# Gate logits carried as extra columns of the V and output matmuls, LN2 sums on ScalarE, and a selection moved right behind the last output matmul, in a convolution-attention block with eight experts

## The chip, the cores and the metric

One NeuronCore of a Trainium2 chip runs the whole block. The metric is the device time of one execution, in microseconds. The engines are named as the profile names them: PE is TensorE (matmuls; PEld its weight loads), DVE is VectorE, ACT is ScalarE, POOL is GpSimd, SP is SyncE, which here only issues transfers. Each engine takes its own instructions in the order in which they are written, and waits on semaphores.

## The reference

```python
# x: 8 images of 16 x 16 pixels, 256 channels
x = x + attention(layernorm(x, eps=1e-6))         # Wq, Wk, Wv, Wo: 256 x 256, with biases
# attention: q, k, v; softmax over the pixels of the same row (scores minus squared distance / (2 sigma^2)),
# softmax over the pixels of the same column likewise; (row part + column part) @ Wo.T + bo
t = x.reshape(2048 tokens, 256)
n = layernorm(t, eps=1e-5)
scores = n @ gate_w.T                              # 8 experts
probs = softmax(scores); top-2 weights, renormalized
expert e: (silu(n @ w1[e].T) * (n @ w3[e].T)) @ w2[e].T      # 256 -> 1024 -> 256
out = t + sum over the two selected experts of weight * expert(n)
```

All data are fp32. A fp32 product is made of three fp32r matmuls over high and low parts (`mm3`), so each matrix that enters one is split into `_hi` (rounded, written by ACT) and `_lo` (the rest, written by DVE or POOL).

## The kernel before

**Phase 1** handles an image (256 tokens, two blocks `m` of 128 rows) per step, with a software pipeline over four images. `phase1` calls `step(i, par, lags)` of each engine for i = 0 to 10; in step i the engines do, for image i (NOW): normalized input xn, its transposes `norm_t`, `xnT_hi` (ACT `norm_hi`) and `xnT_lo` (DVE `norm_lo`), Q and V; for image i-1 (LAST): the scores S, the maxima and `s_neg`, the exps, `p_col`, its transposes into bank 5 and `pT_hi`; for image i-2 (OLD): `pT_lo`, the output matmuls O and the sum into `x_sb`; for image i-3 (OLDEST): LN2 and the gate logits. Wo is folded into the V weights during setup (`vo_hi`, `vo_lo`), so O already is the block's output. One extra column of V (`cq`) carries a row constant of the scores.

The order per engine, within a step, is that of the code:

- PE: `norm_t(i)`, S(i-1), O(i-2), transposes of xn2(i-3), Q(i), V(i), `gate(i)`, transposes of `p_col` (i-1).
- ACT: `norm_hi(i)`, four exps with accumulators (i-1), copy of xn2T, `qT_hi`, `v_hi`, copy of the logits, `pT_hi`.
- DVE: `pT_lo`, `norm_lo(i)`, four maxima (L821, L824), TOP (L831), `s_neg` (L834), `x_sb` (L843), bn_stats and bn_aggr of LN2 (L731, L734), reciprocal of the sums (L856), ratio, `p_col` (L862), `qT_lo` (L869), `cq` (L874), `v_lo` (L875). In steps 1 and 2 `rest_moments` (LN1 statistics of later images) stands behind `s_neg`.
- POOL: xn of image i (two operations), `x_sb` plus the bias `bo_bc` (i-1), rstd of later images in steps 1 to 3, then rstd and xn2 of image i-3 (two operations).
- SP: stores xn2 (to `normed_tokens`, from which the expert tiles gather) and the block's output.

Beside the last steps the first expert's weights are transposed on PE (`first_t`) and split (`first_hi` on ACT, `first_lo` on DVE): 12 units of 512 columns; units 0 to 7 are w1 and w3, 8 to 11 are w2.

**Selection** (DVE L898 to L907) needs the logits of all images. It is followed by counts on PE, by slot numbers, by one-hot tables in four quarters (L947 to L951), by the table matmuls, `slot_row`, the gates' tables (`gates1h`, L962) and the first gather of token rows by POOL.

**Phase 2** runs 36 tiles of 128 slots, sorted by expert: `up` (w1 and w3), silu on ACT, `hid` on DVE, `hidden_t` on PE, `hT_hi`, `hT_lo`, `down`, `weighted` on DVE and a scatter by POOL. In the first three tiles of each expert the next expert's weights are prepared, four units a tile: `prep_unit` (a DVE transpose into one of four buffers wT), ACT's high part, POOL's low part (L384). POOL issues the gather of a tile's tokens ahead of its low parts.

Of the kernel before, what the change touches and what calls it, by code (L numbers as in the profile page):

```python
# [30 lines left out]
VC = D + 2  # L31
# [18 lines left out]
WARM_NORM = 6  # L50
# [49 lines left out]
def build(nc, x, Wq, bq, Wk, bk, Wv, bv, Wo, bo, sigma, gate_w, w1, w2, w3, out):  # L100
# [4 lines left out]
    with ctx:  # L105
# [22 lines left out]
        logits = sb("logits", [P, TT, E])  # L128
# [31 lines left out]
        woT = sb1("woT", [P, KC, D])  # L160
        bq_bc = sb1("bq_bc", [P, KC, P])
        bv_bc = sb1("bv_bc", [P, KC, P])
        bq_col = sb1("bq_col", [P, KC])
# [6 lines left out]
        v_hi = [sb1(f"v_hi{n}", [P, M2, VC], F32R) for n in range(2)]  # L170
        v_lo = [sb1(f"v_lo{n}", [P, M2, VC], F32R) for n in range(2)]
        gate_sb = sb1("gate_sb", [E, D])
        gateT = sb1("gateT", [P, KC, E])
# [20 lines left out]
        st2 = sb1("st2", [P, M2, 6])  # L194
        mv2 = [sb1(f"mv2_{n}", [P, M2, 2]) for n in range(2)]
        ve2 = sb1("ve2", [P, M2])
        rstd2 = sb1("rstd2", [P, M2])
# [14 lines left out]
        xn2T = sb1("xn2T", [P, KC, IMG])  # L212
# [6 lines left out]
        def sbr(name, shape, dt=F32):  # L219
# [15 lines left out]
        behind = sbr("behind", [P, TT])  # L235
        exp2 = sbr("exp2", [P, TT])
# [36 lines left out]
         p_exp, p_ready, p_t, pt_hi, pt_lo, o_mm, xb_ready, x2_ready, ln2_stats, xn2_ready, xn2_t, xn2T_ready,  # L273
         g_mm) = map(sem, (
             "ln1_stats", "xn_ready", "xn_t", "x_hi", "x_lo", "q_mm", "q_hi", "q_lo", "v_mm", "v_hi_ready",
             "v_lo_ready", "s_mm", "smax_ready", "p_exp", "p_ready", "p_t", "pt_hi", "pt_lo", "o_mm", "xb_ready",
             "x2_ready", "ln2_stats", "xn2_ready", "xn2_t", "xn2T_ready", "g_mm"))
        gate_ready, gw_ready, entry_ready, gates1h_ready, gates_mm, rows_ready = map(sem, (
            "gate_ready", "gw_ready", "entry_ready", "gates1h_ready", "gates_mm", "rows_ready"))
# [18 lines left out]
        XT, Q, V, S, PT, O, G = bank[0], bank[1], bank[2:4], bank[4], bank[5], bank[6], bank[7]  # L298

        FT, RK, TB, GB = bank[0:4], PT, S, O  # L300
# [69 lines left out]
        def prep_dst(u, w13, w2T):  # L370

            if u >= 8:
                return w2T[:, 2 * (u - 8):2 * (u - 8) + 2, :].rearrange("p c d -> p (c d)")
            which, k, h = u // 4, u // 2 % 2, u % 2
            return w13[:, k, 2 * h:2 * h + 2, which, :]

# [63 lines left out]
        def _(pool):  # L440
# [15 lines left out]
            def rstd1_of(tiles):  # L456
                ch.link(nc.gpsimd.tensor_scalar(ve1[:, tiles], mv1[:, tiles, 1], 1e-6, None, ALU.add))
                ch.link(nc.gpsimd.tensor_tensor(rstd1[:, tiles], ve1[:, tiles], half[:, tiles], ALU.pow))

            def step(i, par, lags):  # L460
# [9 lines left out]
                if lags & LAST:  # L470
                    if lags == NOW | LAST:
                        pool.wait_ge(bias_summed, 1)
                    view = x_sb[:, rows2(i - 1), :]
                    nc.gpsimd.tensor_tensor(view, view, bo_bc[:].unsqueeze(1).broadcast_to([P, M2, D]),
                                            ALU.add).then_inc(xb_ready, 1)
                if lags == NOW | LAST:
# [5 lines left out]
                                            pattern=[[W, P // W], [0, W]], channel_multiplier=-1).then_inc(bias_ready, 1)  # L482
                if lags == NOW | LAST:
                    pool.wait_ge(ln1_stats, 2)
                    rstd1_of(rest_part(0))
                if lags == NOW | LAST | OLD:
                    pool.wait_ge(ln1_stats, 3)
                    rstd1_of(rest_part(1))
                if lags & START:
                    pool.wait_ge(ln1_stats, 4)  # L490
                    rstd1_of(rest_part(2))
                if lags & OLDEST:
                    pool.wait_ge(ln2_stats, i - 2)
                    apart(pool)
                    ch.link(nc.gpsimd.tensor_scalar(ve2[:], mv2[1 - par][:, :, 1], 1e-5, None, ALU.add))
                    rstd = nc.gpsimd.tensor_tensor(rstd2[:], ve2[:], half[:, 0:M2], ALU.pow)
                if lags == OLDEST:
                    rstd.then_inc(last_rstd, 1)
                elif lags & OLDEST:
                    ch.link(rstd)  # L500

                    pool.wait_ge(xn2_stored[1 - par], (i + par - 2) * 8)

                    apart(pool)
                    ch.link(nc.gpsimd.tensor_tensor(xn2[1 - par][:], x_sb[:, rows2(i - 3), :],
                                                    mv2[1 - par][:, :, 0:1].broadcast_to([P, M2, D]), ALU.subtract))
                    nc.gpsimd.tensor_tensor(xn2[1 - par][:], xn2[1 - par][:], rstd2[:].unsqueeze(2).broadcast_to([P, M2, D]),
                                            ALU.mult).then_inc(xn2_ready, 1)
# [26 lines left out]

            pool.wait_ge(gw_ready, 1)
# [52 lines left out]
        def _(act):  # L589
# [9 lines left out]
            nc.scalar.activation(woT[:], bank[0][:].rearrange("p (c f) -> p c f", c=KC), ACT.Copy).then_inc(woT_ready, 1)  # L599
            act.wait_ge(setup_t, 2)  # L600
            nc.scalar.activation(gateT[:], bank[1][:, 0:KC * E].rearrange("p (c e) -> p c e", c=KC), ACT.Copy)
# [6 lines left out]
            norm_hi(0, 0)  # L608
            act.wait_ge(setup_mm, 3)
            for c in range(KC):  # L610
                nc.scalar.activation(vo_hi[:, c, 0:D + 1], bank[4 + c][:, 0:D + 1], ACT.Copy).then_inc(setup_hi, 1)

            def xn2_copy(i):

                act.wait_ge(xn2_t, i - 2)
# [720 lines left out]
```

## Time and profile before

| | |
|---|---|
| median of 3 runs | 490.84 us (490.53 to 492.31) |
| the profiled execution | 491.6 us, its span from first to last instruction 489.8 us |
| mean granted TensorE clock | 0.963 of 2.4 GHz |
| busy in the span | PE 454.9 us, DVE 294.4, ACT 209.0, POOL 275.8 |
| phase 1 | to about 96 us |
| selection to the first expert matmul | 103.96 to 125.57 us |

In a row of a timeline the columns are: start in us, duration in us, engine, source line, operation, output and inputs with shapes, and how many instructions were merged; in brackets the idle time ahead of it and what ended it. Instructions of one engine overlap a little, so the pace is read from start to start.

### The profile page before, as it was taken

To read this page: it belongs to the slowest core of one execution; us is meant where nothing else is said; L and a number is where in the kernel's file an instruction comes from. 1 tells how busy PE (TensorE), PEld (TensorE's weight loads), DVE (VectorE), ACT (ScalarE), POOL (GpSimd) and SP (SyncE) were. 2 spreads that over 40 slices of the span, in tenths; PEclk is the share of its full clock that TensorE was granted. 3 is DMA by queue.
4 is the path that set the end of the run, shared out by engine and by line. 5 is a ranking of instruction groups with operands and counts; after the bars stand their busy time and mean duration, and the time that the engine had idled before them with its cause. 6 is when DMAs were issued, how large, how long until landed. Compare 5 with 4: busy or idle time off the path is not lost.

```text
span 489.8 us, 10074 instructions
## 1 busy us (share of the span) xinstructions
PE 454.9 (93%) x2895; PEld 400.3 (82%) x2896; DVE 294.4 (60%) x820; ACT 209.0 (43%) x560; POOL 275.8 (56%) x321
## 2 busy tenths in 40 slices
PE   5997999878899999999999999999999999999990
PEld 4997999766788888888878888888888888888870
DVE  4599999679765565566446645664764466444430
ACT  1244655550355455355345534553553355323320
POOL 8186775202467478478527852885687268623221
PEclk9699999859999999999999999999999999999996
DMA  7801121296087179367516841684575111111211
GB/s 235 313 1 47 65 80 51 75 177 121 23 146 149 33 119 166 60 109 132 105 21 107 137 99 21 107 148 88 97 117 118 32 20 28 32 29 24 31 21 11
DMA packets 81288, 42.77 MB, mean 87 GB/s; under 512 B 60808, under 2 KB 79120, under 8 KB 81008
## 3 DMA queue, kind: packets, MB, share of 16 engines
q1 hardware_dynamic: 73728, 32.64, 31.0%
q0 software_dynamic: 7088, 9.84, 11.9%
q8 instruction: 10, 0.16, 0.1%
q14 instruction: 14, 0.11, 0.1%
q10 hardware_dynamic: 448, 0.01, 0.1%
HBM read 33.30 MB, written 9.18 MB: 87 GB/s over the span
## 4 chain that ended last, share of the span: by engine, by line
PE 75%; DVE 16%; issue 3%; DMA 2%; ACT 1%; POOL 1%; SPq 0%; DVEq 0%; POOLq 0%
PE bank L1047 66%; PE bank L1044 10%; DMA wo_sb<-in_L_conv_Wo_dram 2%; DVE st L731 2%; DVE x_sb L843 1%; DVE s_col L821 1%; DVE qT_lo L869 1%; DVE p_col L862 1%; DVE v_lo L875 1%; DVE pT_lo L801 1%; DVE gates1h L962 1%; DVE bank L831 1%; DVE p_ratio L858 1%; DVE xnT_lo L769 1%; DVE lanes1h L947 1%
## 5 line engine op out<-in xcount | busy, mean ns | idle before, releaser
L1047 PE MATMUL bank<-w_hi,xgT_hi 128*128 128x512 f32 x288 | 122.8, 426 | 4.1 <-issue 4.0
L1047 PE MATMUL bank<-w_lo,xgT_hi 128*128 128x512 f32 x288 | 114.0, 396 | 0.0
L1047 PE MATMUL bank<-w_hi,xgT_lo 128*128 128x512 f32 x288 | 113.4, 394 | 0.0
L979 DVE TENSOR_TENSOR hid<-bank,gated 128x256 f32<-128x256 f32 x144 | 60.1, 418 | 79.8 <-ACT gated L691 79.7
L691 ACT ACTIVATE gated<-bank 128x256 f32<-128x256 f32 x144 | 55.4, 385 | 114.1 <-PE bank L1047 113.9
L983 DVE TENSOR_TENSOR hT_lo<-bank,hT_hi 128x256 fp32r<-128x256 f32 x144 | 59.8, 415 | 66.9 <-ACT hT_hi L695 66.9
L569 POOL DMA_INDIRECT out_dram<-y_sb,scatter_idx x36 | 58.0, 1612 | 74.5 <-DVE y_sb L990 56.3
L1047 PE MATMUL bank<-w2T_hi,hT_hi 128*128 128x256 f32 x288 | 87.0, 302 | 0.9 <-DVE hT_lo L983 0.9
L695 ACT ACTIVATE hT_hi<-bank 128x256 fp32r<-128x256 f32 x144 | 55.0, 382 | 75.4 <-PE bank L1044 75.4
L384 POOL TENSOR_TENSOR w_lo<-wT,w_hi 128x512 fp32r<-128x512 f32 x56 | 78.4, 1714 | 11.1 <-ACT w_hi L673 11.1
L1047 PE MATMUL bank<-w2T_lo,hT_hi 128*128 128x256 f32 x288 | 81.0, 281 | 0.0
L1047 PE MATMUL bank<-w2T_hi,hT_lo 128*128 128x256 f32 x288 | 80.9, 281 | 0.0
L1047 PEld LDWEIGHTS bank<-w_hi,xgT_lo 128*128 128x128 f32 x288 | 54.0, 188 | 12.7
L1047 PEld LDWEIGHTS bank<-w_hi,xgT_hi 128*128 128x128 f32 x288 | 54.4, 189 | 11.3 <-issue 6.0
L1004 DVE STREAM_TRANSPOSE wT<-raw 128x512 f32<-128x512 f32 x84 | 56.7, 695 | 9.8 <-issue 9.0
L1047 PEld LDWEIGHTS bank<-w_lo,xgT_hi 128*128 128x128 f32 x288 | 54.6, 190 | 4.7
L1047 PEld LDWEIGHTS bank<-w2T_hi,hT_hi 128*128 128x128 f32 x288 | 54.7, 190 | 2.7 <-DVE hT_lo L983 1.2
L1044 PE MATMUL bank<-ident,hid 128*128 128x128 f32 x288 | 54.9, 272 | 1.2 <-DVE hid L979 1.2
L1047 PEld LDWEIGHTS bank<-w2T_lo,hT_hi 128*128 128x128 f32 x288 | 54.7, 190 | 1.5
L1047 PEld LDWEIGHTS bank<-w2T_hi,hT_lo 128*128 128x128 f32 x288 | 54.5, 189 | 0.0
L553 POOL DMA_INDIRECT xg<-normed_tokens,gather_idx x36 | 36.5, 1015 | 29.0 <-POOL gather_idx L557 29.0
L1044 PEld LDWEIGHTS bank<-ident,hid 128*128 128x128 f32 x288 | 38.9, 140 | 16.2 <-DVE hid L979 2.0
(215 smaller groups left out, 730.7 us busy)
## 6 DMA issues: line engine op xcount, KB each, us to landing
raw<-in_L_ffn_w_dram SPq DMA_DIRECT2D x84, 256.0 KB, 5.0
raw<-in_L_ffn_w_dram SPq DMA_DIRECT2D x3, 1024.0 KB, 13.4
out_dram<-x_sb SPq DMA_DIRECT2D x8, 256.0 KB, 2.1
normed_tokens<-xn SPq DMA_DIRECT2D x8, 256.0 KB, 2.1
x_sb<-in_x_dram SPq DMA_DIRECT2D x2, 512.0 KB, 5.5
x_sb<-in_x_dram SPq DMA_DIRECT2D x1, 1024.0 KB, 10.9
xg<-normed_tokens,gather_idx POOLq DMA_INDIRECT x36, 2.8
out_dram<-y_sb,scatter_idx POOLq DMA_INDIRECT x36, 3.9
```

The lines of the kernel that those rows point to most:

```text
L384: ns.tensor_tensor(prep_dst(u, w13_lo[par], w2T_lo[par]), prep_src(u, banks), prep_dst(u, w13_hi[par], w2T_hi[par]).bitcast(F32), ALU.subt ...
L553: pool.indirect_dma_start(out=xg[:], out_offset=None, in_=xn2_dram, in_offset=bass.IndirectOffsetOnAxis(ap=idx, axis=0)).then_inc(gathered ...
L569: pool.indirect_dma_start(out=out, out_offset=bass.IndirectOffsetOnAxis(ap=scatter_idx[:, 0:1], axis=0), in_=y_sb[:], in_offset=None, comp ...
L691: nc.scalar.activation(gated[q % 2][:], UP[q % 2][:, 0:QW], ACT.Silu).then_inc(silu_ready, 1)
L695: nc.scalar.activation(hT_hi[q][:], HT[q % 2][:, 0:QW].rearrange("p (c t) -> p c t", c=QC), ACT.Copy).then_inc(hT_hi_ready, 1)
L731: ins = nc.vector.bn_stats(st[:, t, :], src(t))
L769: nc.vector.tensor_tensor(xnT_lo[par][:], XT[:].rearrange("p (c t) -> p c t", c=KC), xnT_hi[par][:].bitcast(F32), ALU.subtract).then_inc(x ...
L979: nc.vector.tensor_tensor(hid[q % 2][:], UP[q % 2][:, QW:2 * QW], gated[q % 2][:], ALU.mult).then_inc(hid_ready, 1)
L983: nc.vector.tensor_tensor(hT_lo[q][:], HT[q % 2][:, 0:QW].rearrange("p (c t) -> p c t", c=QC), hT_hi[q][:].bitcast(F32), ALU.subtract).the ...
L1004: nc.vector.transpose(dst, src).then_inc(prep_t, 1)
L1044: return nc.tensor.transpose(ps, src, ident[0:n, 0:n])
L1047: return nc.tensor.matmul(ps, lhsT, rhs, start=start, stop=stop)
```

## The change

The gate's weights are centred (each row less its mean), so that the gate can be applied to tokens that are not normalized, and scaled by rstd afterwards. Eight columns with the centred gate ride in the V matmul (of xn, scaled back by `std1`) and nine columns (eight logits and the mean) are folded through Wo into V, so that they come out of O beside the 256 channels. The xn2 transposes, the gate matmuls and their copies go. O lies in two banks. LN2's variance comes from Square activations of ACT with an accumulator; bn_stats goes. `cq` moves from DVE to ACT. A gate bias is made by six small matmuls in step 1. The logits need no rstd, so the selection starts behind the last O; LN2 of the last image follows it. The first expert's splits are reordered (`ORDER`) and the last four are spread over its first tile, and three of that tile's units for the next expert move to its end.

```diff
 # ACT
+            act.wait_ge(u_mm, 1)
+            nc.scalar.activation(woT[:, :, D:D + NG], bank[1][:, BG:BG + KC * NG].rearrange("p (c e) -> p c e", c=KC), ACT.Copy).then_inc(u_ready, 1)
...
+            def square(i):
+                act.wait_ge(x2_ready, i + 1)
...
+                    last = nc.scalar.activation(squares[:, m, :], x_sb[:, t, :], ACT.Square, bias=logits[:, t, E:NG], scale=-1.0,
+                                                accum_out=sq2[:, t:t + 1])
+                last.then_inc(squared, 1)
...
                     for m in range(M2):
-                        last = nc.scalar.activation(v_hi[par][:, m, :], V[m][:, 0:VC], ACT.Copy)
+                        t = i * M2 + m
+                        nc.scalar.activation(cq[:, m, :], V[m][:, CQ:CQ + 1], ACT.Identity, bias=bqk[:])
+                        nc.scalar.activation(logits[:, t, 0:E], V[m][:, XC:XC + E], ACT.Copy, scale=std1[:, t:t + 1])
+                        last = nc.scalar.activation(v_hi[par][:, m, :], V[m][:, 0:VO], ACT.Copy)
                     last.then_inc(v_hi_ready, 1)
-                if lags & OLDEST and (lags & NOW or not lags & LAST):
-                    gate_copy(i, par)
                 if lags & LAST:
                     act.wait_ge(p_t, i)
                     nc.scalar.activation(pT_hi[:], PT[:].rearrange("p (c t) -> p c t", c=M2), ACT.Copy).then_inc(pt_hi, 1)
...
+                if lags & OLD and lags & NOW:
+                    square(i - 2)
...
+            square(B - 1)
+            act.wait_ge(last_rstd, 1)
...
 # DVE, the step
                     ch.link(ins)
                     dve.wait_ge(v_lo_ready, i)
+                    if lags == NOW | LAST:
+                        dve.wait_ge(g_bias_mm, 1)
+                        nc.vector.tensor_copy(bias_g[:], bank[6][:, BG:BG + NG]).then_inc(g_bias_ready, 1)
...
-                if lags & OLD:
-                    dve.wait_ge(o_mm, i - 1)
-                    dve.wait_ge(xb_ready, i - 1)
...
-                    moments(range(M2), lambda m: x_sb[:, bass.ds((i - 2) * M2 + m, 1), :].rearrange("p t d -> p (t d)"),
-                            st2, mv2[par], ln2_stats)
-                if lags == OLD | OLDEST:
+                if lags & OLD and (lags & NOW or lags & LAST):
+                    expert_logits(i - 2)
+                    joined(i - 2)
+                elif lags & OLD:
                     first_lo(3, 4)
+                    expert_logits(i - 2)
...
 # DVE, behind the scan
+            joined(B - 1)
...
+                if h == TABLE_STEP:
+                    dve.wait_ge(e_exp, 1)
+                    ch.link(nc.vector.tensor_scalar(gw_sum[:], exp2[:], 1.0, None, ALU.add))
...
+            first_lo(4, 5)
             dve.wait_ge(table_mm, 1)
...
-            first_lo(8, 10)
+            first_lo(5, 8)
...
 # DVE, the end of a tile
                 hidden_lo(j, 3)
+                if first:
+                    unit()
+                    unit()
+                    unit()
...
 # PE
-            keep_warm(WARM_NORM)
...
+            def gate_bias():
+                pe.wait_ge(bo_ready, 1)
+                pe.wait_ge(bias_summed, 1)
+                for n in range(3 * KC):
...
                     ins.then_inc(v_mm, 1)
-                if lags & OLDEST and (lags & NOW or not lags & LAST):
-                    gate(i, par)
                 if lags == NOW | LAST:
-                    keep_warm(WARM_FILL)
+                    gate_bias()
...
+            first_t(8, 10)
             tokens(0)
-            keep_hot(HOT_SPLIT)
+            pe.wait_ge(prep_lo, 6)
+            keep_hot(HOT_SPLIT, 1)
...
 # POOL, the step
+                if lags & LAST:
+                    if lags == NOW | LAST:
+                        pool.wait_ge(bias_summed, 1)
+                    if lags == NOW | LAST:
+                        pool.wait_ge(g_bias_ready, 1)
+                        mean_of(slice(0, 2 * M2))
+                    pool.wait_ge(v_hi_ready, i)
...
+                    view = x_sb[:, rows2(i - 1), :]
+                    nc.gpsimd.tensor_tensor(view, view, bo_bc[:].unsqueeze(1).broadcast_to([P, M2, D]),
+                                            ALU.add).then_inc(xb_ready, 1)
                 if lags == NOW | LAST:
                     pool.wait_ge(ln1_stats, 2)
                     rstd1_of(rest_part(0))
+                    mean_of(rest_part(0))
```

`rstd1_of` also makes `std1`, one more small POOL operation. In the first tile PE runs `first_t(10, 11)` and `first_t(11, 12)` behind its first two `up` groups, ACT and DVE the matching splits between their operations, and each `down` waits for its own w2 unit.

## Rows read from the trace of the kernel before

**Rows 1.** Timeline of DVE in one step, 41 to 51 us
```profile
44.65 0.68 DVE L769 TENSOR_TENSOR xnT_lo<-bank,xnT_hi 128x512 fp32r<-128x512 f32 x1
...
46.47 0.34 DVE L831 TENSOR_SCALAR bank<-s_max,cq 128x2 f32<-128x2 f32 x2
...
48.12 0.75 DVE L731 BATCH_NORM_STATS2 st<-x_sb 128x6 f32<-128x256 f32 x2
...
49.19 0.15 DVE L856 RECIPROCAL p_inv<-p_sum 128x4 f32<-128x4 f32 x1
...
49.74 0.62 DVE L862 SCALAR_TENSOR_TENSOR p_col<-p_row,p_ratio,p_col 128x128 f32<-128x128 f32 x2
```

**Rows 2.** Timeline of ACT in the same step, 42 to 52 us
```profile
43.17 0.60 ACT L658 ACTIVATE pT_hi<-bank 128x512 fp32r<-128x512 f32 x1 [2.58 <-PE bank L1044]
43.67 0.59 ACT L606 ACTIVATE xnT_hi<-bank 128x512 fp32r<-128x512 f32 x1
47.23 0.51 ACT L631 ACTIVATE p_col<-s_col,s_neg 128x256 f32<-128x256 f32 x1 [2.97 <-DVE s_neg L834]
...
50.73 0.19 ACT L621 ACTIVATE logits<-bank 128x16 f32<-128x16 f32 x1
51.22 0.60 ACT L658 ACTIVATE pT_hi<-bank 128x512 fp32r<-128x512 f32 x1 [0.30 <-PE bank L1044]
```

**Rows 3.** Timeline of PE, 49 to 60 us: gate and p_col transposes
```profile
49.63 1.06 PE L1047 MATMUL bank<-gateT,xn2T 128*128 128x8 f32 x8
50.55 0.64 PE L1044 MATMUL bank<-ident,p_col 128*128 128x128 f32 x4
...
58.55 0.64 PE L1044 MATMUL bank<-ident,p_col 128*128 128x128 f32 x4
```

**Rows 4.** Timeline of DVE in step 1, 26 to 34 us
```profile
26.93 0.68 DVE L769 TENSOR_TENSOR xnT_lo<-bank,xnT_hi 128x512 fp32r<-128x512 f32 x1
...
28.80 0.35 DVE L831 TENSOR_SCALAR bank<-s_max,cq 128x2 f32<-128x2 f32 x2
...
31.46 0.18 DVE L856 RECIPROCAL p_inv<-p_sum 128x4 f32<-128x4 f32 x1
...
32.05 0.62 DVE L862 SCALAR_TENSOR_TENSOR p_col<-p_row,p_ratio,p_col 128x128 f32<-128x128 f32 x2
```

**Rows 5.** Timeline of PE in setup and step 1, 12 to 33 us
```profile
12.62 1.87 PE L1047 MATMUL bank<-bq_col,wk_sb 128*128 128x1 f32 x8
14.35 1.52 PE L1044 MATMUL bank<-ident 128*128 128x128 f32 x6
...
30.62 1.91 PE L1044 MATMUL bank<-ident 128*128 128x128 f32 x16
```

**Rows 6.** Timeline of POOL in step 1, 23 to 37 us
```profile
25.51 0.23 POOL L457 TENSOR_SCALAR ve<-mv 128x4 f32<-128x4 f32 x1
...
29.29 1.29 POOL L474 TENSOR_TENSOR x_sb<-x_sb,bo_bc 128x512 f32<-128x512 f32 x1
```

**Rows 7.** Timelines of DVE and PE behind the last image, 89 to 104 us
```profile
89.68 0.63 DVE L862 SCALAR_TENSOR_TENSOR p_col<-p_row,p_ratio,p_col 128x128 f32<-128x128 f32 x2
...
90.36 0.66 PE L1044 MATMUL bank<-ident,p_col 128*128 128x128 f32 x4 [1.49 <-DVE p_col L862]
...
103.96 0.29 DVE L898 TENSOR_REDUCE top<-logits 128x16 f32<-128x128 f32 x1 [1.59 <-ACT logits L621]
```

**Rows 8.** Windows: stretch and length, busy by engine, granted clock, DMA
```profile
92.00:95.30 3.30, 3.30 (x18) 3.30 (x17) 0.97 (x2) 1.72 (x4) 0.79 (x1) 0.50 0.25 84
```

**Rows 9.** Timelines of DVE, POOL and PE at the second tile, 135 to 143 us
```profile
136.82 1.30 DVE L1004 STREAM_TRANSPOSE wT<-raw 128x512 f32<-128x512 f32 x2
138.04 0.39 DVE L979 TENSOR_TENSOR hid<-bank,gated 128x256 f32<-128x256 f32 x1
...
139.34 0.38 PE L1044 MATMUL bank<-ident,hid 128*128 128x128 f32 x2
...
139.26 0.99 POOL L553 DMA_INDIRECT xg<-normed_tokens,gather_idx  x1 [0.79 <-POOL gather_idx L557]
```

More of the change, by code:

```diff
@@ L49 @@
 WARM_UP = 12
-WARM_NORM = 6
 WARM_FILL = 16
@@ L193, in build @@
         rstd1 = sb1("rstd1", [P, TT])
[L194 to L197, printed above, removed]
+        std1 = sb1("std1", [P, TT])
+        sq2 = sb1("sq2", [P, TT])
+        ve2 = sb1("ve2", [P, TT])
+        rstd2 = sb1("rstd2", [P, TT])
+        shift2 = sb1("shift2", [P, TT])
+        squares = sb1("squares", [P, M2, D])
         xn = [sb1(f"xn{n}", [P, M2, D]) for n in range(2)]
@@ L675, in _ @@
             phase1(act, step)
-            first_hi(8, UNITS)
-            act.wait_ge(second_ready, 1)
-            nc.scalar.activation(exp2[:], behind[:], ACT.Exp).then_inc(e_exp, 1)
+            square(B - 1)
+            act.wait_ge(last_rstd, 1)
+            act.wait_ge(xn2_stored[1], 16 * (B // 2))
+            for m in range(M2):
+                t = (B - 1) * M2 + m
+                last = nc.scalar.activation(xn2[1][:, m, :], x_sb[:, t, :], ACT.Identity, bias=shift2[:, t:t + 1], scale=rstd2[:, t:t + 1])
+            last.then_inc(xn2_ready, 1)
+            act.wait_ge(behind_ready, 1)
+            nc.scalar.activation(exp2[:], behind_s[:], ACT.Exp).then_inc(e_exp, 1)
             nc.scalar.activation(fetched[:, 1:2], ident[0:1, 0:1], ACT.Silu)
@@ L706, in tile @@
                 silu(j, 0)
-                unit()
-                unit()
+                if first:
+                    first_hi(10, 11)
+                else:
+                    unit()
+                    unit()
                 silu(j, 1)
                 hidden_hi(j, 0)
+                if first:
+                    first_hi(11, 12)
                 silu(j, 2)
@@ L718, in tile @@
                 unit()
+                if first:
+                    unit()
+                    unit()
+            first_hi(8, 10)
             tokens_hi(0)
@@ L1012, in unit @@
                         break
-                unit()
-                unit()
+                if first:
+                    first_lo(8, 9)
+                else:
+                    unit()
+                    unit()
                 hidden(j, 0)
-                if not first:
+                if first:
+                    first_lo(9, 10)
+                else:
                     weighted(j)
-                unit()
+                    unit()
                 hidden(j, 1)
                 hidden_lo(j, 0)
+                if first:
+                    first_lo(10, 11)
                 hidden(j, 2)
+                if first:
+                    first_lo(11, 12)
                 unit()
@@ L1028, in tile @@
                 hidden_lo(j, 3)
+                if first:
+                    unit()
+                    unit()
+                    unit()
             tokens_lo(0)
@@ L1095, in _ @@
             norm_t(0)
+            pe.wait_ge(gateT_ready, 1)
+            for ec in range(KC):
+                for fc in range(KC):
+                    ins = mm(bank[1][:, BG + ec * NG:BG + (ec + 1) * NG], wo_sb[:, fc, ec:D:KC], gateT[:, fc, :], *ends[fc])
+            ins.then_inc(u_mm, 1)
             pe.wait_ge(wv_in, 16)
@@ L1284, in tile @@
                 if nth == 0:
-                    pe.wait_ge(prep_lo, 10 if first else (e + 1) * UNITS)
+                    pe.wait_ge(prep_lo, 8 if first else (e + 1) * UNITS)
                 pe.wait_ge(xg_lo, j + 1)
@@ L1288, in tile @@
                 up(j, 0, 1, par)
-                if not first:
+                if first:
+                    first_t(10, 11)
+                else:
                     down(j - 1, NQ - 1, 1 - par if nth == 0 else par)
```

278 lines of the change are left out of this document (151 added, 127 removed).

## The prediction

> **What bounds the kernel now.** I read three things in order: the timeline of one repeated attention step, engine by engine; the timeline of the first steps; and the timeline from the last image to the second expert tile. In the repeated step the transposes of p_col start 8.00 us apart [rows 3], and VectorE and TensorE are both full: VectorE goes from p_col to p_col without a gap, TensorE has the gate matmuls right ahead of those transposes. ScalarE waits for both. So a step gets shorter only if whichever chain remains longest gets shorter, and not by the work taken away. From the end of p_col of image 7 (90.31) to the first instruction of the selection (103.96) lie 13.65 us [rows 7], and these are a plain chain of waits. From the second tile on the experts are TensorE's, one tile after the other, and the change leaves that loop alone. The profiled execution took 491.6 us for a span of 489.8; the median of the runs shown is 490.84, and I move all of these by the same sum.
>
> **The change part by part.**
>
> *Setup.* TensorE loses six warming transposes, 1.3 us at the pace it has there (1.52 with the drain of the last) [rows 5]. It gains two transposes of the bias (0.43) and four fp32 matmuls for the folded gate; four such with one column take 1.52 (from 12.62 to the six transposes' weights at 14.14, eight instructions) [rows 5]. The wider V-output product adds 0.1. Sum +0.8. Lower bound 0.1, if the clock rises earlier for the denser work; upper bound 1.8, if it rises later. The three VectorE operations on the gate weights sit ahead of the first statistics, which wait for x anyway; uncovered they would cost under 1 us, and the TensorE queue ahead of the first transposes hides that too.
>
> *Step 1, the new wait.* VectorE now waits for the gate bias matmuls between the maxima of image 0 and TOP. Those matmuls stand in TensorE's queue behind Q and V of image 1, which need xnT_lo of image 1, which VectorE makes just ahead of the maxima. First, xnT_lo: ScalarE does four small operations more (cq and logits) ahead of xnT_hi, 0.19 each by the old logits copy [rows 2], so it starts at about 27.5 and not 26.93 [rows 4]. It takes 0.68; Q and V take 3.0 (27.61 to 30.62) [rows 4, 5]; six gate-sized fp32 matmuls 1.4 (four take 0.92, 49.63 to 50.55 [rows 3]), 0.2 to drain, 0.2 for the copy out. TOP starts at 33.0, and not at 28.80: +4.2. Behind it wait s_neg, the exps, and p_col.
>
> *Step 1, POOL.* GpSimd waits for that copy too (the bias goes into the means), and behind it stand two small additions (0.25 each), the x_sb addition (1.3), and rstd and both halves of xn for image 2: 3.78 from ve to the x_sb behind xn (25.51 to 29.29) [rows 6], plus std1 and one more mean, 0.7. That ends at 39.3. TensorE alone would come to the xn transposes of image 2 at 33.0 + 2.66 (TOP to the reciprocal) + 1.21 (to the end of p_col) [rows 4] + 0.05 + 0.5 = 37.4. So POOL is late next, by 1.9: +6.1 in all. Step 2 returns 0.75: there the third part of the LN1 statistics already covers the exps, so the removed LN2 statistics (1.07, 48.12 to 49.19 [rows 1]) come off, less about 0.3 for the gate rows. Image 1's p_col ends 5.35 late, beside the setup.
>
> *Steps 2 to 7, the squares.* TensorE loses the xn2 transposes and the gate (0.92 [rows 3]) and VectorE the statistics (1.07 [rows 1]). But the two Squares stand in ScalarE's queue between pT_hi and the next xnT_hi, and behind xnT_hi wait xnT_lo, the maxima and everything else. Their nearest row is the 256-wide exp with its accumulator, 0.51 [rows 2]; two are 1.02. Lower bound 0.8 without most of the read-out. The new cycle: p_col to transposes 0.05 [rows 7]; to pT_hi 0.67 (50.55 to 51.22) [rows 2, 3]; to the next operation 0.50 (43.17 to 43.67) [rows 2]; squares 1.02; xnT_hi with its signal 0.62 [rows 2]; xnT_lo to TOP 1.82 [rows 1]; TOP to reciprocal 2.66, which is the exps' own time [rows 4]; to the end of p_col 1.17 [rows 1]. Sum 8.51, against 8.00. The squares of steps 2 to 6 stand ahead of an xnT_hi: five times 0.51 = +2.55. TensorE then idles 1.6 us per step. ScalarE's four small operations (0.76) fit into the removed copies (0.50 and 0.19) and the 0.30 that it idled ahead of pT_hi [rows 2]; at the upper bound of a 256-wide exp each they would not, and cost up to 1 us a step. POOL stays below 7.2 us a step, and SyncE's stores follow it with nothing behind them.
>
> The Trainium skill (ScalarE: Activation LUTs, What ACT_TABLE_LOAD costs) has every function at one speed per element and one fixed price for a pointer operand. An estimate from its figures is 0.40 for such a Square ahead of the read-out, where the exp row has 0.42; by the page the sum would fall by about 0.15.
>
> *Selection right behind O.* From the end of p_col of image 7: transposes and pT_hi 1.35, pT_lo 0.68, signals; O starts at 2.1 (the gate that stood ahead of it is gone). O runs at half clock, as it does now [rows 8]: twelve times 0.222 plus the drain, 2.8. Two gate rows with their chain 0.45. The selection starts 5.4 behind p_col, and not 13.65: -8.25. If O got the full clock, 1.2 more. The join, squares, rstd, xn2 and both stores of image 7 (some 7 us, an estimate by the prices above) run beside the counts and the one-hot tables, which cover them; uncovered they would hold up the first gather, by that much at most.
>
> *Behind the selection.* VectorE's join stands ahead of the counts (+0.3), three gate operations of 0.2 (a reciprocal starts the next in 0.22 [rows 4]) and one split unit stand in the table, a short chain is saved: +0.8. Then two units' transposes and ScalarE copies (0.49 and 0.50 each) stand ahead of the first tokens' copy: +1.1. In the first tile, eight more transposes (0.9), a removed wait of 1.2 for hid, and ScalarE held by a late unit ahead of hidden_hi (0.75): +0.4, between -0.7 and +0.8.
>
> *Second tile.* Three of the four next-expert transposes move to the end of the first tile's VectorE queue, 0.65 each [rows 9]. Behind them stands the second tile's hid, which now ends at 138.43 for a transpose at 139.34 [rows 9], 0.9 to spare. Two us late, and waiting once for a buffer, gives a stall of 1.3. POOL splits the same three units at 1.3 each and only then issues the second tile's gather (139.26 now [rows 9]), about 4 us late (three splits of 1.3). What the gather has to spare no row shows; with the stall of 1.3 it can cost 0 to 2.6 more, taken as 0.9. Together +2.2; lower bound zero.
>
> *Sum:* 0.8 + 5.35 + 2.55 - 8.25 + 0.8 + 1.1 + 0.4 + 2.2 = +4.95; with 4.9, a profiled execution of 496.5 and a median of **495.7**.
>
> **Rivals.**
> - *The gate bias does not hold step 1* (not slower): it would have to be done before the maxima end at about 29.4. Then 5.35 falls to 0.5: 490.9. The queues speak against it. Chance 0.08.
> - *The squares hide.* Without them the cycle above is 7.49, so five times 1.02 comes off: 490.6. It is not slower from where they cost the cycle under half of that. For it: ScalarE waits for others in every step, but at other places of it (0.30 ahead of pT_hi, the rest ahead of the exps). Chance 0.12.
> - *The second tile does not stall.* 493.5. For it: 0.9 is to spare, and TensorE's own waits in the first tile would hide part of it. Chance 0.15.
> - *The clock falls inside the steps.* TensorE's 1.49 us of idling ahead of the last p_col transposes was followed by 3.3 us at 1.2 GHz [rows 7, 8]; the changed steps idle 1.6 each. Each fall costs up to 1.65, of which the idle time covers some: 0 to 1.6 for each of six steps, taken as 5 in all, 500.7. Against it: four dense matmul groups fill the rest of each step. Chance 0.12. The Trainium skill (TensorE: Matmul & The Clock Gate, A second HAM failure mode: psum-queue depth-cycling) reports a kernel whose short idles between matmul groups made the clock oscillate; no row here shows that in the repeated steps.
>
> **How the numbers follow.** The forecast has 0.50, and 0.03 is left for a case not listed. About 0.5% (2.45 us) is what a measurement can tell from no change: faster is below 488.4, slower above 493.3. The forecast gives slower 0.44, same 0.06; the first rival same 0.05, faster 0.03; the second 0.08 and 0.04; the third slower 0.08, same 0.06, faster 0.01; the clock slower 0.12; the rest 0.01 each. Slower 0.65, same 0.26, faster 0.09. The low bounds together (setup 0.1, squares 0.8, no second-tile stall, first tile -0.7) reach 491, the rivals below that; the upper ones and the clock 501. I take 490.0 to 501.0.
>
> **What would show it.** Right: TOP of image 0 near 33 and waiting for TensorE; the xn transposes of image 2 released by POOL near 39; steps of 8.5 with xnT_lo released by xnT_hi, and xnT_hi starting a microsecond behind pT_hi; 5.4 us from the last p_col to the selection; the second tile's first hid transpose late. Wrong: steps of 7.7, or 5 us less in the first two steps. The prediction fails if the first steps cost much less than 5, since the tail gives back only what is worked out above.

## The result and the profile after

| | before | after |
|---|---|---|
| median of 4 runs each, us | 491.57 (490.53 to 493.91) | 505.41 (502.93 to 506.28) |
| ratio | | 1.0266, 95% interval 1.0220 to 1.0311 |
| profiled execution, its span, us | 491.6, 489.8 | 502.93, 501.2 |
| mean granted clock of it | 0.963 | 0.966 |

Slower, as forecast, but by 13.8 us where 4.9 were forecast, and above the range. The profiled execution is the fastest of the changed kernel's; the others had spans of 503.1 to 504.5 at mean clocks of 0.953 to 0.957. So the trace shows 11.4 of the 13.8 us. Cut at events that both traces have (start to start unless said otherwise; p_col is numbered by image):

| stretch | before | after | change | forecast |
|---|---|---|---|---|
| span's start to first matmul of Q | 22.22 | 23.98 | +1.76 | +0.8 |
| to p_col 0 | 9.83 | 13.82 | +3.99 | +4.2 |
| p_col 0 to 1 | 9.75 | 12.04 | +2.29 | +1.15 |
| p_col 1 to 3 | 15.95 | 18.31 | +2.36 | +1.02 |
| p_col 3 to 6 | 24.02 | 25.60 | +1.58 | +1.53 |
| p_col 6 to end of 7 | 8.54 | 8.41 | -0.13 | 0 |
| to the selection | 13.65 | 4.33 | -9.32 | -8.25 |
| selection, to its scan | 4.30 | 5.51 | +1.21 | 0 |
| scan to slot_row | 10.86 | 11.46 | +0.60 | +0.8 |
| to first token transposes | 5.00 | 6.54 | +1.54 | +1.1 |
| first tile, to the next ones | 9.89 | 9.43 | -0.46 | +0.4 |
| second tile | 9.48 | 14.91 | +5.43 | +2.2 |
| the rest | 346.31 | 346.86 | +0.55 | 0 |

Step 1 on VectorE and on TensorE, after (for [rows 4]; idle time in brackets):

```profile
34.48 0.17 DVE L900 COPY bias_g<-bank 128x9 f32<-128x9 f32 x1 [3.47 <-PE bank L1126]
34.57 0.34 DVE L903 TENSOR_SCALAR bank<-s_max,cq 128x2 f32<-128x2 f32 x2
...
37.80 0.61 DVE L928 SCALAR_TENSOR_TENSOR p_col<-p_row,p_ratio,p_col 128x128 f32<-128x128 f32 x2
```
```profile
38.47 1.12 PE L1123 MATMUL bank<-ident,p_col 128*128 128x128 f32 x4 [4.12 <-DVE p_col L928]
40.76 1.11 PE L1123 MATMUL bank<-ident,xn 128*128 128x128 f32 x4 [1.17 <-POOL xn L490]
41.52 0.56 PE L1126 MATMUL bank<-xnT_hi,qT_hi 128*128 128x256 f32 x1
41.88 0.41 PE L1126 MATMUL bank<-xnT_lo,qT_hi 128*128 128x256 f32 x1
```

VectorE waits 3.47 us for the gate's bias, then TensorE 4.12 for p_col 0 and 1.17 for GpSimd's xn of image 2: the two forecast waits. What was not in the sum: four transposes take 1.12 instead of 0.66 [rows 7], and a matmul of the scores 0.41 instead of 0.28. That is TensorE at half clock (1.2 of 2.4 GHz). The windows, after, with the granted clock third from the end, show it in two stretches (35 to 45 and 60 to 65 us), and not at the last O (for [rows 8]):

```profile
35.00:40.00 5.00, 1.12 (x4) 0.72 (x4) 4.58 (x19) 4.14 (x17) 4.50 (x9) 0.67 0.00 0
40.00:45.00 5.00, 4.24 (x25) 4.25 (x26) 2.10 (x7) 0.81 (x2) 4.67 (x8) 0.65 0.01 2
60.00:65.00 5.00, 5.00 (x32) 5.00 (x31) 3.72 (x15) 2.06 (x6) 3.66 (x5) 0.66 0.00 0
104.00:107.00 3.00, 2.94 (x22) 2.56 (x21) 2.26 (x7) 2.38 (x7) 1.55 (x3) 1.00 0.00 0
```

The same column in the setup, before and after:

```profile
20.00:22.00 2.00, 2.00 (x14) 1.80 (x12) 1.86 (x6) 0.66 (x2) 0.00 (x0) 0.93 0.84 324
```
```profile
20.00:22.00 2.00, 2.00 (x6) 1.51 (x5) 1.90 (x4) 0.00 (x0) 0.00 (x0) 0.50 0.94 370
```

A later step on ScalarE, after (for [rows 2]): the squares stand between pT_hi and xnT_hi.

```profile
78.04 0.60 ACT L694 ACTIVATE pT_hi<-bank 128x512 fp32r<-128x512 f32 x1
78.54 0.50 ACT L657 ACTIVATE squares<-x_sb,logits 128x256 f32<-128x256 f32 x1
...
79.03 0.50 ACT L657 ACTIVATE squares<-x_sb,logits 128x256 f32<-128x256 f32 x1
...
79.52 0.59 ACT L641 ACTIVATE xnT_hi<-bank 128x512 fp32r<-128x512 f32 x1
```

They cost 0.98 us, and the regular period is 8.53, for a forecast of 8.51; before it was 8.00 [rows 3].

The selection on VectorE and GpSimd beside it, after (for [rows 7]):

```profile
106.49 0.29 DVE L963 TENSOR_REDUCE top<-logits 128x16 f32<-128x128 f32 x1
106.81 0.72 DVE L964 TENSOR_TENSOR eq<-logits,top 128x128 f32<-128x128 f32 x1
107.56 1.08 DVE L965 TENSOR_TENSOR eq<-eq,rank_w 128x128 f32<-128x128 f32 x1
```
```profile
106.34 1.04 POOL L536 TENSOR_TENSOR xn<-x_sb,logits 128x512 f32<-128x512 f32 x1 [0.20 <-POOL rstd L528]
107.46 1.04 POOL L537 TENSOR_TENSOR xn<-xn,rstd 128x512 f32<-128x512 f32 x1
```

Two instructions that take 0.29 each elsewhere take 0.72 and 1.08. Each ends some 0.15 us behind the end of a GpSimd instruction that it overlaps (107.38, 108.50). The maximum at 106.49, which reads one tensor, keeps its 0.29 beside the first of these.

The second tile on TensorE and GpSimd, after (for [rows 9]):

```profile
140.59 0.38 PE L1126 MATMUL bank<-w2T_hi,hT_hi 128*128 128x256 f32 x1 [0.77 <-DVE hT_lo L1049]
...
147.14 0.44 PE L1123 MATMUL bank<-ident,hid 128*128 128x128 f32 x2 [1.16 <-DVE hid L1045]
...
154.34 0.50 PE L1123 MATMUL bank<-ident,xg 128*128 128x128 f32 x2 [2.85 <-DMA xg<-normed_tokens,gather_idx]
```
```profile
144.74 3.79 POOL L401 TENSOR_TENSOR w_lo<-wT,w_hi 128x512 fp32r<-128x512 f32 x3 [3.57 <-ACT w_hi L711]
148.46 0.20 POOL L589 COPY gather_idx<-slot_row 128x1 uint32 x1
149.45 0.99 POOL L585 DMA_INDIRECT xg<-normed_tokens,gather_idx  x1 [0.79 <-POOL gather_idx L589]
```

The gather is issued behind three splits, 10.2 us later than before [rows 9], while the tile itself begins only 5.4 later, and TensorE waits 2.85 us for it. It is late by the issue, and it also lands more slowly. The same gather from issue to landing (the last number, in us), before and after, with weight loads that SP issues beside it after:

```profile
xg<-normed_tokens,gather_idx POOLq DMA_INDIRECT x1, 2.8
```
```profile
xg<-normed_tokens,gather_idx POOLq DMA_INDIRECT x1, 4.8
```
```profile
150.48 4.26 SPq L432 DMA_DIRECT2D raw<-in_L_ffn_w_dram  x4
```

### The profile page after: what moved, and what is told of

It reads as the page before. It is cut to its first block, busy times and chain, and to the rows that moved or that the text cites. A ratio compares the mean times of both kernels' runs of the same rounds, so it can differ in the third digit from the quotient of the medians.

```text
span 501.2 us, 9930 instructions
## 1 busy us (share of the span) xinstructions
PE 446.1 (89%) x2799; PEld 390.6 (78%) x2800; DVE 290.2 (58%) x794; ACT 218.1 (44%) x613; POOL 281.2 (56%) x340
## 4 chain that ended last, share of the span: by engine, by line
PE 74%; DVE 10%; ACT 5%; DMA 4%; issue 3%; POOL 2%; SPq 0%; POOLq 0%; DVEq 0%; ACTq 0%
PE bank L1126 65%; PE bank L1123 10%; DMA wo_sb<-in_L_conv_Wo_dram 2%; ACT p_col L667 1%; DMA xg<-normed_tokens,slot_row 1%; DVE s_col L890 1%; DVE p_col L928 1%; DMA xg<-normed_tokens,gather_idx 1%; ACT p_row L669 1%; ACT squares L657 1%; POOL w_lo L401 1%; DVE lanes1h L1007 1%; DVE bank L903 0%; DVE p_ratio L924 0%; DVE s_row L893 0%
## 5 line engine op out<-in xcount | busy, mean ns | idle before, releaser
L1126 PEld LDWEIGHTS bank<-w_hi,xgT_hi 128*128 128x128 f32 x288 | 54.3, 189 | 11.4 <-issue 6.2
```

Source lines behind the costliest of these rows:

```text
L1126: return nc.tensor.matmul(ps, lhsT, rhs, start=start, stop=stop)
```

## Experiments

"This" below is the changed kernel unless another is named; ratios are to the kernel before.

**1. The gate's bias earlier.**

```diff
 # PE, step 1, behind the scores of image 0
+                if lags == NOW | LAST:
+                    gate_bias()
...
-                if lags == NOW | LAST:   # was behind V of image 1
-                    gate_bias()
```

> The changed kernel with one edit: TensorE computes the gate's bias in step 1 right behind the scores of image 0, ahead of Q and V of image 1, and not behind them. Theory (the wait for the gate's bias holds VectorE and GpSimd in step 1, and the idle time that it makes on TensorE brings the half clock of 38.5 to 43.4): the negated maxima of image 0 come some 4 us earlier, p_col of image 0 near 34 instead of 37.80, no slice at half clock behind it, p_col of the last image ends near 95.5 instead of 102.16, and the whole is 6.5 us shorter than the changed kernel: a span of 494 to 496, 1.010 times the kernel before. Rival (the squares on ScalarE hold the steps anyway, so that the first steps' delay is only moved into them): p_col of image 0 is early, but that of the last image comes under 3.5 us earlier, and the span stays above 497.5.

Measured: p_col 0 starts at 33.79, 4.0 earlier, of which 0.53 lie ahead of the first Q, where the edit changes nothing; the last one ends at 98.62, only 3.54 earlier, because p_col 0 to 1 still takes 12.37. Span 500.1, ratio 1.0206 (1.0172 to 1.0239). The VectorE wait is shown; the 12.37 are not the squares', as the rival had it:

```profile
34.46 0.66 PE L1123 MATMUL bank<-ident,p_col 128*128 128x128 f32 x4 [1.57 <-DVE p_col L928]
36.74 1.12 PE L1123 MATMUL bank<-ident,xn 128*128 128x128 f32 x4 [1.63 <-POOL xn L490]
```

TensorE's timeline: it still waits for GpSimd, and the transposes behind that are at half clock. O fell to half clock too, so that the selection began 5.58 behind the last p_col, not 4.33, and so did the third expert tile, behind the wait for its gather: 11.03 instead of 9.62. These two falls take back 2.7 of the 3.54.

**2. GpSimd's queue as well.** With experiment 1, xn of image 2 goes ahead of the sums that need the bias.

```diff
 # POOL: biased(i) is the old block of the two sums
-                if lags & LAST:                     # step 1: wait for the bias, then sums, rstd, and xn in step 2
...
+                if lags == NOW | LAST | OLD:        # step 2, behind xn of image 2
+                    pool.wait_ge(bias_summed, 1)
+                    pool.wait_ge(g_bias_ready, 1)
+                    mean_of(slice(0, 4 * M2))
+                    biased(i - 1)
```

> The kernel of the first experiment (gate's bias behind the scores of image 0) with a second edit: in step 1 GpSimd first makes the second part's reciprocal deviations and the normalized image 2, and only then, in step 2, waits for the gate's bias and does the sums that need it. Theory (the other half of the first steps' loss is GpSimd's queue: normalized image 2 stands behind the wait for the gate's bias and the sums, and TensorE's wait of 1.63 us for it is followed by scores at half clock): the transposes of normalized image 2 no longer wait, the scores of image 1 run at full clock, the period between the p_col of images 0 and 1 falls from 12.37 to 9.5 to 10.2 us (9.75 in the kernel before), p_col of the last image ends near 96, and the span is 497 to 498.5. Rival (TensorE's wait of 1.57 us for p_col alone brings the half clock): the second period stays above 11.2 us and the span above 499.3.

Measured: p_col 0 to 1 takes 8.94, the last p_col ends at 95.35, span 496.6, ratio 1.0177 (1.0145 to 1.0209). TensorE waits 1.57 for p_col, as in experiment 1, yet the next transposes and scores are at full speed:

```profile
34.46 0.66 PE L1125 MATMUL bank<-ident,p_col 128*128 128x128 f32 x4 [1.57 <-DVE p_col L930]
34.95 0.60 PE L1125 MATMUL bank<-ident,xn 128*128 128x128 f32 x4
```

So the last p_col ends 6.8 us earlier than in the changed kernel (102.16 to 95.35), and 0.56 of it lie ahead of the first Q: the two queues together cost some 6.2 us. Between 50 and 60 us, at O and in the third expert tile (11.15) the clock still fell.

**3. Work in TensorE's wait.** 36 matmuls behind `gate_bias()`; nothing reads their output.

```diff
                     gate_bias()
+                    pe.wait_ge(consts, 2 + 9)
+                    for n in range(36):
+                        mm(bank[7][:, 0:2 * P], ones[:], lane_no[:].rearrange("p l s -> p (l s)"), True, True)
```

> The changed kernel with 36 matmuls of 256 columns, whose output nothing reads, behind the gate's bias in step 1, so that TensorE works through most of its wait of 4.1 us for p_col of image 0; the wait itself stays. Theory (the half clock of 38.5 to 43.4 costs time of its own, by late scores of image 1, and sets on the half clock of 60 to 64): both stretches run at full clock, p_col of the last image ends 1 to 2 us earlier than 102.16, the span is 499.5 to 500.5. Rival (the half clock is hidden behind GpSimd's late normalized images): the clock rises but p_col of the last image moves by under 0.4 us and the span stays within 0.5 us of 501.2.

Measured: the clock of 35 to 45 us is 1.00, and p_col 0 to 1 takes 10.79 instead of 12.04 with GpSimd's wait still there (1.63): the half clock cost 1.25 of that stretch. The last p_col ends 1.08 earlier, though p_col 0 was 0.73 later. But span 501.7, ratio 1.0231 (1.0194 to 1.0267): the clock falls elsewhere. It is 0.66 from 50 to 55 us, the third expert tile takes 11.13 instead of 9.62, and now O is at half clock, so that the selection starts 5.53 behind p_col. The window over O:

```profile
104.00:107.00 3.00, 3.00 (x19) 2.92 (x17) 1.07 (x5) 1.19 (x3) 2.56 (x4) 0.67 0.02 5
```

The cost of the half clock is shown; a gain for the whole kernel is not.

**4. The squares one step later.**

```diff
 # ACT
                 if lags & NOW and lags & LAST:
                     norm_hi(i, par)
+                if lags & OLDEST and lags & LAST:
+                    square(i - 3)
...
-                if lags & OLD and lags & NOW:       # was behind pT_hi
-                    square(i - 2)
```

> The changed kernel with one edit: ScalarE's squares of an image stand one step later, behind the next image's xnT_hi and ahead of the exponentials, where ScalarE waits for the maxima, and no longer between pT_hi and xnT_hi. Theory (the 0.98 us of the two squares stand on the path from pT_hi to xnT_hi, xnT_lo and the maxima): the period of p_col in steps 5 to 7 falls from 8.53 to between 7.5 and 8.0, p_col of the last image ends 3 to 5.5 us earlier than 102.16, the span falls to 496 to 498. Rival (the period of 8.53 is set by VectorE and GpSimd, and the squares only fill the slack): the period stays above 8.35 and the span within 1 us of 501.2.

Measured: periods of 8.66 to 8.72 from p_col 3 to 6, span 500.6, ratio 1.0244 (1.0183 to 1.0305). The rival's number, but neither's reason in full: xnT_lo no longer waits for ScalarE, and p_col itself grew, as it meets GpSimd's xn. Timelines of VectorE and GpSimd:

```profile
75.75 1.47 DVE L928 SCALAR_TENSOR_TENSOR p_col<-p_row,p_ratio,p_col 128x128 f32<-128x128 f32 x2
```
```profile
76.03 1.04 POOL L490 TENSOR_TENSOR xn<-xn,rstd 128x512 f32<-128x512 f32 x1 [0.18 <-POOL xn L488]
```

**5. GpSimd's order as well.** With experiment 4, the second normalization goes behind the next image's first one.

```diff
 # POOL, behind xn of image i
+                if 4 <= i <= B:
+                    normed(i - 4)                   # was normed(i - 3) at the end of the step
```

> The kernel of the second experiment (squares one step later on ScalarE) with a second edit: GpSimd makes the next image's normalized x first and the second normalization behind it, so that its work on x stands earlier and not beside VectorE's p_col. Theory (the 0.98 us won on ScalarE were lost because p_col, whose operands are all in SBUF, takes 1.4 us instead of 0.61 when GpSimd's normalization runs at the same time): p_col takes 0.61 to 0.7 us in steps 4 to 7, the period falls from 8.5 to 8.7 to between 7.6 and 8.0, p_col of the last image ends 98 to 99, the span is 497.5 to 499. Rival (another wait holds the period, such as the reciprocals' wait for the exponentials or TensorE's for normalized x): p_col is short but the period stays above 8.3 and the span above 500.

Measured: from p_col 3 to 6 periods of 7.86, 8.27 and 7.85, with p_col at 0.61, 1.02 and 0.62 us: with p_col short again the squares' move shows, as 0.68 of a period (8.53 to 7.85), and p_col's excess comes and goes with GpSimd's order. The whole did not follow: p_col 0 to 1 took 12.37 again and 2 to 3 took 10.93 with a p_col of 2.31, so the last one ends at 101.07; span 500.0, ratio 1.0242 (1.0215 to 1.0270).

**6. The third tile's gather first.**

```diff
 # POOL, tile(), behind gather(j + 1); the first expert is the plain number 0
+                if isinstance(e, int) and e == 0 and nth == 0:
+                    units = units[:1]
+                if isinstance(e, int) and e == 0 and nth == 1:
+                    units = units_of(0, e, more)[1:] + units
```

> The changed kernel with one edit: GpSimd takes one of its four splits of the first tile and leaves three for the second tile, behind the gather of the third tile's tokens, which it issues first. Theory (the gather stands in GpSimd's queue behind three late splits and lands 2.85 us late): the wait of 2.85 us before the token transposes of the third tile falls under 0.4 us, and the span is 2.4 to 2.9 us shorter than 501.2. Rival (the gather's delay is covered by another wait of the second tile, such as the hidden columns of VectorE or the splits' own consumers, which then come late): the wait moves elsewhere and the span is under 1 us shorter.

Measured: the wait is gone, and the second tile takes 11.93 instead of 14.91. Span 500.4, though the last p_col ended 1.64 later than in the changed kernel; ratio 1.0169 (1.0125 to 1.0213), under the changed kernel's interval. The other 2.45 us over the kernel before (9.48) stay, so the gather is 3.0 of this tile's 5.4. TensorE:

```profile
153.61 0.39 PE L1130 MATMUL bank<-ident,xg 128*128 128x128 f32 x2
```

**7. Image 6's second normalization behind the selection.**

```diff
+                    if lags == OLD | OLDEST:
+                        pool.wait_ge(second_ready, 1)
                     pool.wait_ge(squared, n + 1)
```

> The changed kernel with one edit: GpSimd waits for the end of the selection before it normalizes image 6 for the second time. Theory (two of the selection's instructions take 0.72 and 1.08 us because this normalization runs beside them): the selection takes 4.3 to 4.5 us from its first maximum to the counts' scan instead of 5.51, slot_row comes 1.0 to 1.2 us earlier behind p_col of the last image, and the span is 0.8 to 1.2 us shorter than 501.2. Rival (they are slow for a reason of their own): 5.4 us or more, and no gain.

Measured: the selection takes 4.29, as the theory has it, and the way from its scan to slot_row 12.95 instead of 11.46: no gain, ratio 1.0290 (1.0256 to 1.0324); the span of 503.8 also has the third expert tile at half clock (11.18). The same normalization now holds the counts (VectorE, GpSimd):

```profile
112.78 0.96 DVE L983 TENSOR_SCALAR n_f<-n_t 128x8 f32<-128x8 int32 x1
...
113.98 0.89 DVE L985 TENSOR_TENSOR t_beg<-t_end,n_f 128x8 f32<-128x8 f32 x1
```
```profile
112.67 1.04 POOL L538 TENSOR_TENSOR xn<-x_sb,logits 128x512 f32<-128x512 f32 x1 [0.20 <-POOL rstd L530]
113.79 1.06 POOL L539 TENSOR_TENSOR xn<-xn,rstd 128x512 f32<-128x512 f32 x1
```

**8. All together**, with one edit more: the second expert's first loads ahead of the last store.

```diff
 # SP
+                if lags == OLDEST:
+                    load_raw(1, (0, 1), 8)          # were behind the last store
```

> The changed kernel with all edits together: gate's bias behind the scores of image 0, GpSimd's normalized image 2 ahead of the sums that need the bias, squares one step later and GpSimd's second normalization behind the first, image 6's second normalization behind the selection, the second expert's first two weight loads ahead of the last store, and the third tile's gather ahead of GpSimd's late splits. Theory (the losses are separate waits, and add up): p_col of the last image ends 92 to 93.5, the selection takes 4.3 to 4.5 us, the first gather lands about 3 us after its issue, no wait over 0.4 us ahead of the third tile's tokens, a span of 487 to 490.5 and 0.993 to 1.003 times the kernel before. Rival (each gain is caught by the next wait, or TensorE's clock falls at another place): p_col of the last image later than 95, or a span of 492 and more, 1.005 times the kernel before.

Measured: 497.17 us, ratio 1.0129 (1.0107 to 1.0150), span 493.2. The last p_col ends at 94.14, between the theory's 93.5 and the rival's 95; the selection takes 4.28, the second tile 11.92: those gains add up. The span does not, and there the rival is right: scan to slot_row takes 13.12 (experiment 7's loss), and the first tokens wait, because the gather needs the last store, which SP issued behind eight loads. That reading is argued from the trace, as the loads' edit had no run of its own. The gather itself, with those loads out of its way, takes 2.9 us from issue to landing, where it took 5.4 in the changed kernel. TensorE and SP:

```profile
124.93 0.51 PE L1143 MATMUL bank<-ident,xg 128*128 128x128 f32 x2 [2.99 <-DMA xg<-normed_tokens,slot_row]
```
```profile
108.10 8.19 SPq L434 DMA_DIRECT2D raw<-in_L_ffn_w_dram  x8
116.33 1.39 SPq L443 DMA_DIRECT2D normed_tokens<-xn  x1
```

**9. Without these two edits**, and with the squares of image 6 ahead of the splits of step 8.

```diff
 # ACT, behind the exps of image 7
+                        square(i - 2)
-                        first_hi(0, 3)
+                        first_hi(0, 2)
...
-                    first_hi(3, 4)
-                    square(i - 2)
-                    first_hi(4, 6)
+                    first_hi(2, 6)
```

> The kernel with all edits, without its two edits that the last runs speak against (image 6's second normalization held until the selection's end, and the weight loads ahead of the last store), and with ScalarE's squares of image 6 ahead of the first expert's splits of step 8, so that GpSimd's second normalization of image 6 ends before the selection begins. Theory (both edits only moved the loss: the normalization went beside the counts and the table, and the loads in front of the store that the first gather waits for): p_col of the last image ends near 94, the selection takes 4.3 to 4.6 us, the path from its end to slot_row 11.3 to 11.6 us and not 13.1, the first tokens' transposes wait under 1.2 us for the gather, and the span is 488 to 490.5, 2.5 to 5 us under the kernel with all edits and 0.994 to 1.002 times the kernel before. Rival (the first gather stays late behind another store, or the clock falls behind the shorter steps): the first tokens wait over 2 us, or the span is 492 and more.

Measured: 492.18 us against 491.73, ratio 1.0014 (0.9999 to 1.0030), span 489.9; selection 4.29, scan to slot_row 11.44, first tokens' wait 0.80. Level with the kernel before.

**10. And work in TensorE's waits of steps 2 and 3.**

```diff
 # PE, ahead of the wait for p_ready
+                if i in (2, 3):
+                    pe.wait_ge(consts, 2 + 9)
+                    for n in range(16):
+                        mm(bank[0][:, 0:2 * P], ones[:], lane_no[:].rearrange("p l s -> p (l s)"), True, True)
```

> The same kernel with 16 matmuls of 256 columns, whose output nothing reads, behind V in steps 2 and 3, where TensorE waits for p_col. Theory (TensorE's wait of over 2 us in step 2 is followed by scores at half clock in step 3, which cost some 0.9 us): no slice at half clock between 30 and 95 us, the period of the third p_col 8.0 to 8.9 instead of 9.45, and a span 0.5 to 1.2 us under the kernel without the fill. Rival (the fill changes nothing that ends last, or delays p_col's transposes): within 0.4 us, or longer.

Measured: 490.08 us, ratio 0.9972 (0.9956 to 0.9988), span 488.8. The windows of experiment 9 and, below, of this one:

```profile
55.00:60.00 5.00, 5.00 (x35) 5.00 (x35) 3.48 (x17) 1.86 (x9) 4.20 (x6) 0.78 0.04 13
96.00:99.00 3.00, 3.00 (x18) 3.00 (x18) 1.13 (x2) 1.22 (x3) 1.04 (x1) 0.64 0.25 87
```
```profile
55.00:60.00 5.00, 5.00 (x44) 5.00 (x43) 4.83 (x21) 2.94 (x10) 4.45 (x6) 1.00 0.31 108
96.00:99.00 3.00, 2.90 (x24) 2.71 (x22) 2.27 (x7) 1.84 (x5) 1.20 (x2) 1.00 0.25 86
```

The clock no longer falls in the steps nor at O, which the edit leaves alone (why O keeps it now is not shown); p_col 2 to 3 takes 8.90 instead of 10.15, and the selection starts 4.41 behind p_col instead of 5.62. Its first p_col came 1.49 later, so the span won only 1.1. This version is 0.3% faster than the kernel before, by the median; the shortest executions of the two are level (489.45 and 489.46).

## Why the prediction was wrong

The direction held, and the forecast waits are in the trace; the sum was 6.5 us short in the profile (4.95 forecast, 11.4 measured). Of these, 3.2 lie in the second tile, 2.5 between p_col 0 and p_col 3, and 1.0 in the setup. By its steps:

- *Second tile: the step that failed most.* The forecast took 0.9 for the gather, between 0 and 2.6. It is 2.85, above the upper bound; experiment 6 takes it away. The lateness was sized about right: the gather is issued 4.8 us later into the tile, for "about 4". What was put at nothing is that it would land more slowly, 4.8 us from its issue and not 2.8, beside the next expert's weight loads, which also stand later (SP issues some at 150.48). With 2.8 the wait would be some 0.85 (an estimate, 2.85 less 2.0). The hid wait is 1.16 (1.3 forecast). Not in the list: 0.77 for hT_lo at the head of the tile and 0.65 spread over it. 5.43 for 2.2.
- *Step 1.* +3.99 for 4.2: right, and experiment 1 returns 3.48 of it (first Q to p_col 0 in 10.34). GpSimd is late behind it, as written. But this step did not price the clock: +2.29 for 1.15, of which experiment 3 puts 1.25 on the half clock behind TensorE's idle 4.12 and 1.17 us.
- *Steps 2 to 7.* Periods of 8.53 for 8.51. Counted from transposes to transposes of p_col (50.53, 59.72, 68.82), two of five were longer, 9.19 and 9.10; in the table both fall into p_col 1 to 3, 1.34 over the forecast. The first has a p_col of 1.27 us beside GpSimd, the second a stretch at half clock (60 to 65 us). The clock rival, at 0.12, was taken for all six steps alike; it came in two. The Trainium skill (TensorE: Matmul & The Clock Gate, A second HAM failure mode: psum-queue depth-cycling) tells of a clock that oscillates with short idles; the regular steps, which idle 1.60 to 1.66 us each, kept 1.00 here; of two steps that idled 2.04 and 2.31 us the second was followed by 1.2 GHz.
- *Squares.* Their 0.98 are as priced (1.02). That the cycle without them is 7.49 was not borne out: in experiment 4 contention took their place, and experiment 5 found 7.85 to 8.27. What holds the 7.85 stays open.
- *Setup.* 1.76 against 0.8, just under the upper bound of 1.8. 0.52 come from Wo, whose transposes start later (11.77, not 11.25), and 1.24 from TensorE behind them (10.97 to 12.21 us). There the priced terms, from start to start, are 1.31 less for the warming transposes, 0.41 for the bias, 1.57 for the folded gate and 0.35 for the wider product: 1.02. The other 0.22 are matmuls that both kernels have, at half clock in other stretches: before, the clock was back up in the window of 20 to 22 us (0.93), after it was not (0.50), which is the condition that the upper bound named. In the ten experiments, which leave that stretch alone, the way from Wo's transposes to the first Q took 12.07 to 13.67.
- *Selection behind O.* 4.33 for 5.4: O got the full clock, the 1.2 named for that. This was luck: in experiments 1, 2, 3 and 9 O fell to half clock. The selection then lost 1.21 to GpSimd's normalization of image 6, which the forecast did not name there.
- *Table, first tokens, first tile.* +1.68 for +2.3. The first gather took 5.4 us from issue to landing and not 3.0, as the weight loads, late behind the last store, ran beside it (2.9 in experiment 8, where they were issued earlier); TensorE waited 0.45.

Open: 0.55 us behind the second tile, and the 2.4 us by which the runs' medians differ by more than the profiled executions; no slower one was profiled. The experiments show two places where such a difference can come from, and that sum to it: O at half clock costs 1.2 us (experiments 1, 2, 3 and 9), and the third expert tile, behind its late gather, 1.4 to 1.6 (experiments 1, 2, 3 and 7).

## What to carry to other kernels

When work is moved into another engine's queue, price what that engine does beside the others too: here VectorE operations that read two tensors in SBUF were held by GpSimd's normalization, and moving one of them moved the loss. A wait on TensorE can cost, beyond its own length, the work behind it at half clock (1.2 to 1.6 us each time here, though not behind every wait), so a new wait is priced with the step behind it. When work is put later, the transfers that stand behind it in its queue go later too, and meet other transfers there (2.8 us became 4.8); they are better issued ahead of it.

## What the runs showed of the hardware

- VectorE instructions that read two tensors in SBUF end with the GpSimd instruction that they meet: 0.29 became 0.72 and 1.08, 0.17 (t_beg) 0.89, a p_col pair of 0.61 up to 2.31. So did n_f, a conversion that reads one (0.17 became 0.96). Others kept their times beside the same GpSimd work: those with one operand in PSUM (maxima 0.42, x_sb 0.87 for two), and of those on SBUF alone the selection's maximum (0.29), the reciprocals (0.18) and the statistics (1.39 for four). The Trainium skill (SBUF — State Buffer, Who interferes with whom) has an exclusive lock on ports that VectorE and GpSimd share, held for a whole instruction; the rows agree: a block until the end, not a common slowing.
- ScalarE's small operations with a pointer operand (cq, logits) follow one another at 0.15 us, where 0.19 was taken from the old copy's duration.
- The same wait of 1.93 us ahead of the last O was followed by 1.2 GHz in experiments 1 and 3 and by 2.4 in the changed kernel: where the clock falls moved with edits far ahead (it fell at O in experiments 1, 2, 3 and 9).
- A gather of 128 token rows took 2.8 to 3.0 us from issue to landing in the kernel before, and longer beside the weight loads (4.8 and 5.4 in the changed kernel, 4.3 and 5.9 in experiment 4).
- The granted clock that a trace shows can disagree with its durations: in experiments 3 and 7 it is 1.00 from 12 to 24 us, while the eight matmuls of the wider product take 3.88 us there, as in the changed kernel, where it is 0.50.
